# A last tile of 490 nodes cut into 250 and 240, the 250 made inside the last round of edges

## The chip, the cores and the metric

One NeuronCore of one Trainium2 chip. The metric is the device time in microseconds (us) of one launch of the whole program; lower is better. Its engines work beside each other and meet at semaphores: TensorE (PE; PEld is its weight load), VectorE (DVE), ScalarE (ACT), GpSimd (POOL) and SyncE (SP, which here only issues transfers).

## The reference

A graph network of two layers on 6250 nodes of 128 features and 100000 edges of 8 types. The edges are sorted by target, and the targets crowd at the low nodes:

```python
dst = minimum((6250 * uniform(100000) ** 2).astype(int32), 49999)   # then sorted
h = relu(layernorm(x))
h = relu(h @ proj_w.T + proj_b)
for l in range(2):
    trans = einsum('nh,tdh->tnd', h, edge_W[l])          # 8 products of every node
    agg = segment_sum(trans[edge_type, src], dst)        # sums over the edges by target
    gi, gh = agg @ wih.T + bih, h @ whh.T + bhh          # each cut into r, z, n
    r, z = sigmoid(gi_r + gh_r), sigmoid(gi_z + gh_z)
    n = tanh(gi_n + r * gh_n)
    h = relu((1 - z) * n + z * h)
return x + h @ out_w.T + out_b
```

## The kernel before

**Start.** The nodes lie in tiles of 480 (`TILE`), each in four chunks of 120 rows; twelve such tiles (`LATE` is 12) and a last one of 490, five chunks of 98. SP loads x in seven transfers and one for the last tile. DVE takes the statistics of the rows in three parts (`statistics`, `variances`, `scales`), with the square root on ScalarE between (`deviations`); POOL normalizes (`normalize`); PE turns the rows and projects; ScalarE and DVE make the state `hT` (feature by node, float32) and a table of the rows in three bfloat16 parts that add up to the float32 value, by `first_part`, `left`, `second_part` and `last_part`. SP stores the table. Ahead of the first part's square root both ScalarE (line 743) and DVE (line 1395) wait for four transfers of biases, of which the out bias, `outb`, is the last.

**Edges.** The edges are cut into 49 rounds of 16 groups of 128. A head of the rounds goes by a matrix of counts and is not touched here. In every other round POOL gathers the table's rows of the sources (line 635, one gather a group), four batches of four groups; DVE makes one-hot codes of type and target within a window (`one_hots`); PE sums rows by code (`sum_by_code`, line 1159), ScalarE copies the sums (lines 857 and 880), PE multiplies by the eight type weights (`by_type`, line 1167), and DVE adds the windows to `acc` (`add_windows`, line 1740), which holds the sums by feature and node. The last round, 48, has a short fourth batch; its last two batches share one product (`end_types`, line 1253).

**Nodes inside the rounds.** As the edges are sorted, a tile's sums are whole before the edges end. A schedule, computed on DVE from the least target of each later round (`schedule`, line 1574), says in which round a tile begins, at most one a round and none in the last. Each engine reads it (`round_tile`) and carries the tile's pieces under a condition (`piece`): the gate products on PE (`gate`, line 1053; line 1059 waits for the tile before), the sigmoids and tanh on ScalarE (lines 784, 788, 792), the state's products and sums on DVE (`before_tanh`, `new_state`), the turn to rows on PE (line 1078, or line 1080 with the output weights in layer 1), and for layer 0 the three parts of the new table rows: cast (line 805), subtraction (line 1519, `left_rows`), cast (line 809), subtraction (line 1534), then SP's store. Layer 1 has only the addition of x (line 1525) and the store of the output. Each engine takes its work in the order of the program; in a round DVE does `left_rows` and `last_part` after the one-hots of the fourth batch.

**End of a layer.** After the last round each engine passes a condition, `If(first < LATE)`: its body, which is executed only where the schedule did not get through all twelve tiles or the edges need another pass, is long (all rounds once more and a loop over the tiles left). Then comes the tile of 490 by itself, with banks of its own. In the last round PE has already multiplied its state by the weights of r and z (`end_gates_h`); the product of hn (`end_gate_hn`) and those on `acc` come behind the condition. In layer 1 `before_tanh` first adds the out bias to x (line 1483).

## Time and profile before

| | us |
|---|---|
| median of 3 runs (lowest, highest) | 1636.12 (1635.45, 1638.14) |
| the profiled execution | 1632.83 |
| its span, first to last instruction | 1630.9 |
| busy PE, POOL, DVE, ACT | 1408.7, 1192.2, 802.0, 497.2 |
| mean granted clock of PE | 0.957 |

The span is what the profiler saw between the first and the last instruction; busy times are sums over an engine's instructions, and they overlap. The chain of waits follows the work that ended last back to what released it.

### The profile page before, as it was taken

The page shows a single profiled execution, that of the slowest core. Times are in us where ns is not written, and L with a number is a line of the kernel's source. Part 1 is how long each engine was busy: PE and PEld are TensorE (multiplying, and loading weights), DVE is VectorE, ACT ScalarE, POOL GpSimd, SP SyncE. Part 2 cuts the span into 40 slices and gives each one's busy share as a digit, 9 for nine tenths or more (in the row PEclk, how much of TensorE's full clock was granted, in tenths as well). Part 3 has the DMA queues.
Part 4 walks back from the last instruction along what each step waited for, and adds up shares of the span by engine and source line. Part 5 has one row for each costly group of instructions (what it writes and reads, how often), then busy time and mean ns, then how long its engine had stood idle before and what let it go on. Part 6 is the DMA issues. An engine that isn't in the chain of part 4 may idle for free.

```text
span 1630.9 us, 32387 instructions
## 1 busy us (share of the span) xinstructions
PE 1408.7 (86%) x10419; PEld 997.1 (61%) x10420; DVE 802.0 (49%) x3340; ACT 497.2 (30%) x946; POOL 1192.2 (73%) x1278
## 2 busy tenths in 40 slices
PE   6689998999998868988875999999999987898886
PEld 4456665666565646766653656656656555677765
DVE  7877372735442356566444223323624225555544
ACT  5353251716153123333221111111716212222222
POOL 7577777777777777777745777777777777777773
PEclk9799999999999989999897999999999988999989
DMA  7725849384754433333325898886354473333331
GB/s 167 193 79 158 274 132 302 102 280 131 251 183 112 132 87 96 96 95 95 95 60 178 277 308 280 302 264 181 80 164 113 129 175 102 90 97 89 89 86 50
DMA packets 183251, 251.84 MB, mean 154 GB/s; under 512 B 24302, under 2 KB 156555, under 8 KB 183115
## 3 DMA queue, kind: packets, MB, share of 16 engines
q0 software_dynamic: 58176, 119.22, 26.5%
q1 hardware_dynamic: 122948, 130.73, 25.8%
q8 instruction: 78, 1.28, 0.3%
q10 hardware_dynamic: 1991, 0.13, 0.1%
q14 instruction: 58, 0.48, 0.1%
HBM read 211.87 MB, written 38.12 MB: 153 GB/s over the span
## 4 chain that ended last, share of the span: by engine, by line
PE 35%; POOL 30%; issue 13%; DVE 9%; DMA 9%; ACT 2%; DVEq 2%; ACTq 0%; SPq 0%; POOLq 0%
POOL gath L635 30%; PE ps L1116 6%; PE ps L1093 6%; PE ps L1188 5%; PE ps L1053 5%; DMA gath<-node_table,srcT 5%; PE ps L1180 4%; PE ps L1167 3%; PE ps L1159 3%; DMA blocks<-node_table 2%; DMA kept_counts<-counts 2%; DVE acc L1760 1%; DVE work L1618 1%; DVE acc L1740 1%; ACT counts L832 1%
## 5 line engine op out<-in xcount | busy, mean ns | idle before, releaser
L635 POOL DMA_INDIRECT gath<-node_table,srcT x1212 | 1157.5, 955 | 406.7 <-issue 360.0
L1760 DVE TENSOR_TENSOR acc<-ps,acc 128x16 f32 x864 | 150.6, 174 | 549.5 <-PE ps L1188 425.2
L1116 PE MATMUL ps<-counts,blocks 128*128 128x504 f16 (+3 forms) x1764 | 388.8, 372 | 10.3 <-DMA blocks<-node_table 9.6
L894 ACT COPY sums_sb<-ps 128x512 f32<-128x512 f32 x216 | 126.2, 585 | 610.4 <-PE ps L1180 592.5
L1116 PEld LDWEIGHTS ps<-counts,blocks 128*128 128x128 bf16 x1764 | 168.3, 98 | 182.2 <-DMA blocks<-node_table 17.9
L1180 PE MATMUL ps<-onehot,gath 128*128 128x128 bf16 x2592 | 185.3, 223 | 61.8 <-DMA gath<-node_table,srcT 55.8
L1180 PEld LDWEIGHTS ps<-onehot,gath 128*128 128x128 bf16 x2592 | 164.1, 100 | 105.1 <-DMA gath<-node_table,srcT 71.0
L1188 PE MATMUL ps<-sums_sb,wT 128*128 128x128 f32 x1728 | 219.9, 282 | 9.3 <-ACT sums_sb L894 9.3
L1188 PEld LDWEIGHTS ps<-sums_sb,wT 128*128 128x128 f32 x1728 | 209.6, 196 | 18.1 <-ACT sums_sb L894 11.3
L1093 PE MATMUL ps<-work 128*128 128x392 bf16 x983 | 193.8, 331 | 22.1 <-DVE work L1618 9.8
L832 ACT CAST counts<-ps 128x392 f16<-128x392 f32 x429 | 186.3, 497 | 65.1 <-PE ps L1093 53.1
L1167 PEld LDWEIGHTS ps<-sums_sb,wT 128*128 128x128 f32 x1344 | 162.2, 198 | 17.6 <-issue 11.2
L1697 DVE TENSOR_SCALAR onehot<-iota_n,narrow_code 128x132 bf16<-128x132 bf16 x864 | 172.1, 272 | 0.1
L1167 PE MATMUL ps<-sums_sb,wT 128*128 128x96 f32 x1344 | 165.3, 280 | 7.5 <-ACT sums_sb L880 5.5
L1093 PEld LDWEIGHTS ps<-work 128*128 128x128 bf16 x983 | 86.1, 98 | 110.1 <-issue 48.6
L1740 DVE TENSOR_TENSOR acc<-ps,acc 128x24 f32 x348 | 63.6, 183 | 181.9 <-PE ps L1167 129.6
L1159 PE MATMUL ps<-onehot,gath 128*128 128x192 bf16 x1044 | 106.5, 257 | 35.2 <-DMA gath<-node_table,srcT 26.9
L1159 PEld LDWEIGHTS ps<-onehot,gath 128*128 128x128 bf16 x1044 | 92.4, 102 | 60.4 <-issue 40.7
L1053 PE MATMUL ps<-hT,wT 128*128 (+1 forms) x156 | 89.2, 659 | 22.7 <-DVE work L1519 10.2
L857 ACT COPY sums_sb<-ps 128x768 f32<-128x768 f32 x80 | 62.8, 797 | 145.9 <-PE ps L1159 126.4
L1616 DVE TENSOR_SCALAR work<-iota_h,lo_place 128x384 bf16<-128x384 f16 (+8 forms) x192 | 91.5, 477 | 14.6 <-PE ps L1093 14.3
L1662 DVE TENSOR_SCALAR onehot<-iota_b,code 128x192 bf16<-128x192 bf16 x352 | 85.1, 305 | 0.0
(201 smaller groups left out, 795.8 us busy)
## 6 DMA issues: line engine op xcount, KB each, us to landing
blocks<-node_table SPq DMA_DIRECT2D x84, 672.0 KB, 5.3
kept_counts<-counts SPq DMA_DIRECT2D x28, 882.0 KB, 8.2
counts<-kept_counts SPq DMA_DIRECT2D x28, 882.0 KB, 8.4
gath<-node_table,srcT POOLq DMA_INDIRECT x1212
node_table<-gath SPq DMA_DIRECT2D x12, 360.0 KB, 3.6
node_table<-work SPq DMA_DIRECT2D x12, 360.0 KB
counts<-in_x_dram SPq DMA_DIRECT2D x1, 2880.0 KB
out_dram<-counts SPq DMA_DIRECT2D x12, 240.0 KB
```

Source lines behind the costliest of these rows:

```text
L635: nc.gpsimd.indirect_dma_start(out=gath[:, b, j, :], out_offset=None, in_=tables[l], in_offset=bass.IndirectOffsetOnAxis(ap=index, axis=0) ...
L832: act.copy(counts[:, :, at:at + T], unit_ps[u % 3].rearrange("p (a t) -> p a t", t=T)) \
L894: act.copy(n_sb[:, b // 2, b % 2 * BG:(b % 2 + 1) * BG, :], narrow_sums[b % 2]) \
L1053: last = nc.tensor.matmul(to[:, 0:columns(i)], wT[:, w + (s - 1) * G3 + g, :], of[:, cols], start=start and at == part[0], stop=stop and a ...
L1093: last = nc.tensor.matmul(unit_ps[u % 3], hot_lo[:, at:at + GE], hot_hi[:, g % HI_SPACE, :], start=(g == COUNTED[u][0]), stop=(g == COUNTE ...
L1116: last = nc.tensor.matmul(head_ps[:, 0:COLS[share]], blocks[:, j % 2, at, part * H:(part + 1) * H], counts[:, a, 0:COLS[share]], start=(i ...
L1159: last = nc.tensor.matmul(sums[b % 2][:, j // 2, j % 2, :], gath[:, place, j, part * H:(part + 1) * H], onehot[:, b, j, :], start=(part == ...
L1167: last = nc.tensor.matmul(win_ps[b % 2][:, 0:groups * WIN].rearrange("p (g w) -> p g w", g=groups), wT[:, W_EDGE + l * T + t, :], s_sb[:, ...
L1180: last = nc.tensor.matmul(narrow_sums[b % 2][:, j, :], gath[:, i % PLACES, j, part * H:(part + 1) * H], onehot[:, b, j, 0:NCODES], start=( ...
L1188: last = nc.tensor.matmul(narrow_ps[q].rearrange("p (g w) -> p g w", g=2 * BG), wT[:, W_EDGE + l * T + t, :], n_sb[:, q, :, t * NARROW:(t ...
L1697: last = nc.vector.tensor_scalar(onehot[:, b, j, 0:NCODES_MADE], iota_n[:, :, 0:NCODES_MADE // CODE_ROWS], narrow_code[:, ds(group - HEADS ...
L1760: nc.vector.tensor_tensor(win, narrow_ps[q][:, g * NARROW:(g + 1) * NARROW], win, ALU.add) \
```

## The change

The last tile is cut in two. `MID` has 250 nodes (two chunks of 125), `END` 240 (two chunks of 120); there are fourteen tiles and 52 chunks of rows instead of thirteen and 53, and one transfer more wherever x, the tables or the output are moved by tile. The schedule may begin `MID`, and only `MID`, in the last round, if all twelve tiles have begun before. Its pieces stand in `last_round` of each engine. `END` works in the second half of the work tiles (columns 256 and up) and of the table's staging tile, so that it waits for nothing of `MID`'s. All three products of `END`'s state, hn too, stand in the last round, behind the copy of the third batch's sums. The condition behind the round is turned: `If(first > LATE)` holds the last tile, and the long body is in its `Else`, where both tiles are made one after the other. The out bias of `END` is added in the last round. In the rounds before (the wide ones, `one_round`) `left_rows` comes ahead of the fourth batch's one-hots. At the start ScalarE waits for the biases after the first two square roots and DVE after the second part's variances; the third square root comes one tile earlier in ScalarE's order.

```diff
-NODE_ROWS, END_ROWS = 120, 98
+NODE_ROWS, MID_ROWS, END_ROWS = 120, 125, 120
+MID_COLS, END_COLS = MID_ROWS * MID_CHUNKS, END_ROWS * END_CHUNKS
...
+def in_work(t, i):
+    at = of_tile(i, 0, 0, HALF)
+    return t[:, at:at + columns(i)]
...
-        end_r, end_in, end_hn, end_z = (ps[:, b, 0:END_COLS] for b in (6, 3, 5, 7))
+        end_r, end_in, end_hn, end_z = (ps[:, b, 0:END_COLS] for b in (3, 0, 1, 5))
...  # ScalarE
-            act.wait_ge(bias_in, 64)
             deviations(0)
             relu_yT(0)
             deviations(1)
+            act.wait_ge(bias_in, 64)
...
-                if i == STAT_TILES + 1:
+                if i == STAT_TILES:
                     deviations(2)
...  # ScalarE, last round, after the copy of batch b
+                        if begin is not None and b == 0:
+                            piece(act, begin, gates_mid, l + 1)
+                        elif begin is not None and b == 1:
+                            piece(act, begin, gate_z, l + 1, MID)
+                        elif begin is not None and b == 2:
+                            piece(act, begin, new_h, l + 1, MID)
+                        elif begin is not None and l + 1 < L:
+                            piece(act, begin, new_rows, l + 1, MID)
...  # PE, last round
                     sum_by_code(k, places[0][0], 0, places[0][1])
+                    if begin is not None:
+                        piece(pe, begin, gates_mid, k, l + 1)
                     by_type(k, 0)
                     sum_by_code(k, places[1][0], 1, places[1][1])
-                    if begun is not None:
-                        pe.wait_ge(st[l + 1]["rem_done" if l + 1 < L else "out_done"], begun + 1)
-                        end_gates_h()
+                    if begin is not None:
+                        piece(pe, begin, gate_z, l + 1, MID)
                     by_type(k, 1)
                     sum_by_code(k, places[2][0], 2, places[2][1])
+                    if begin is not None:
+                        pe.wait_ge(es[l]["acc_added"], (k + 4) * BG)
+                        pe.wait_ge(es[l]["sums_copied"], k + 5)
+                        end_gates_h()
                     sum_by_code(k, places[3][0] - 16 * (BG - LAST_GROUPS), 3, places[3][1], LAST_GROUPS)
+                    if begin is not None:
+                        piece(pe, begin, to_rows, l + 1, MID)
                     end_types(k)
...
-                with pe.If(first < LATE):
-                    gate(s, 0, end_r, LATE, "h", start=False)
+                with pe.If(first > LATE):
+                    last_tile(s)
+                with pe.Else():
...  # DVE, start
             step(statistics(*NORM_PARTS[0]))
             variances(0)
+            scales(0)
+            step(statistics(*NORM_PARTS[1]))
+            variances(1)
             dve.wait_ge(bias_in, 64)
...  # DVE, schedule
-                step(nc.vector.tensor_copy(may_end[:, MAY:ROUNDS - 1], ones_row[:, 0:ROUNDS - 1 - MAY]))
+                step(nc.vector.tensor_copy(may_end[:, MAY:], ones_row[:, 0:ROUNDS - MAY]))
...
+                step(nc.vector.tensor_scalar(ended[:, 0:ROUNDS - 1], ended[:, 0:ROUNDS - 1], float(LATE), None, ALU.min))
                 step(nc.vector.tensor_tensor_scan(count[:], may_end[:], ended[:], 0.0, ALU.add, ALU.min))
+                step(nc.vector.scalar_tensor_tensor(out=count[:, ROUNDS - 1:], in0=count[:, ROUNDS - 1:], scalar=float(LATE),
+                                                    in1=count[:, ROUNDS - 2:ROUNDS - 1], op0=ALU.is_gt, op1=ALU.add))
...  # DVE, wide rounds
                         add_windows(k, g0, b)
+                        if b == 3:
+                            piece(dve, begin, left_rows, l + 1, tile)
                         one_hots(g0 + ROUND, b)
...
-                        elif b == 3:
-                            piece(dve, begin, state_parts, l + 1, tile)
+                        elif b == 3 and l + 1 < L:
+                            piece(dve, begin, last_part, l + 1, tile)
...  # DVE, last round
+                def new_state_mid(s):
+                    new_state(s, MID)
+                    add_out_bias(s, END)
...
+                        if begin is not None and b == 0:
+                            piece(dve, begin, before_tanh, l + 1, MID)
+                        elif begin is not None and b == 2:
+                            piece(dve, begin, new_state_mid, l + 1)
+                            piece(dve, begin, left_rows, l + 1, MID)
```

## Rows read from the trace of the kernel before

**Rows 1.** Page, the chain that ended last: shares of the span by engine.

```profile
PE 35%; POOL 30%; issue 13%; DVE 9%; DMA 9%; ACT 2%; DVEq 2%; ACTq 0%; SPq 0%; POOLq 0%
```

**Rows 2.** Chain in order of time, end of the span: start, us, what.

```profile
1606.99 3.30 DMA gath<-node_table,srcT
...
1611.57 2.24 PE ps L1253 x16
...
1615.96 3.05 issue
1619.02 0.07 DVE counts L1483
...
1619.76 0.73 DVE work L1491
```

**Rows 3.** Timeline, last rounds and tail of layer 1.

```profile
1600.14 1.14 DVE L1740 TENSOR_TENSOR acc<-ps,acc 128x24 f32 x4 [0.20 <-issue]
...
1606.21 1.92 PE L1167 MATMUL ps<-sums_sb,wT 128*128 128x96 f32 x16
...
1617.50 0.67 ACT L784 ACTIVATE work<-ps,brz 128x490 f32<-128x490 f32 x1 [5.98 <-PE ps L1053]
...
1624.65 2.45 PE L1080 MATMUL ps<-wT,work 128*98 128x128 f32 x10 [5.55 <-ACT work L800]
1627.14 0.82 DVE L1525 TENSOR_TENSOR counts<-ps,counts 98x640 f32<-98x640 f32 x1 [3.19 <-PE ps L1080]
```

**Rows 4.** Chain in order of time, end of layer 0.

```profile
849.08 2.81 issue
...
861.40 3.90 DMA node_table<-work
```

**Rows 5.** Groups by line and shape: busy, mean ns of one, idle before.

```profile
L1508 DVE TENSOR_TENSOR work<-work 128x480 f32<-128x480 f32 x24 | 16.0, 665 | 0.8
...
L883 ACT COPY sums_sb<-ps 128x384 f32<-128x384 f32 x2 | 1.0, 482 | 1.1 <-PE ps L1159 1.1
```

**Rows 6.** Timeline, the start.

```profile
9.35 0.17 DVE L1370 TENSOR_TENSOR blocks<-blocks 120x12 f32<-120x12 f32 x1
...
11.34 0.21 ACT L717 ACTIVATE blocks<-blocks 120x12 f32<-120x12 f32 x1 [3.62 <-DMA outb<-in_L_gnn_out_b_dram]
...
28.77 10.74 POOL L613 TENSOR_SCALAR blocks<-counts,blocks 120x128 f32<-120x128 f32 x25 [1.76 <-DVE blocks L1381]
...
45.77 0.69 ACT L730 CAST gath<-ps 98x640 bf16<-98x640 f32 x1 [0.65 <-PE ps L978]
```

**Rows 7.** Timeline, last rounds of layer 0: start, us, engine line, operation, count, idle before.

```profile
830.28 1.13 DVE L1740 TENSOR_TENSOR acc<-ps,acc 128x24 f32 x4 [0.20 <-issue]
...
832.26 0.68 DVE L1519 TENSOR_TENSOR work<-ps,work 120x512 f32<-120x512 f32 x1
...
833.50 0.79 ACT L880 COPY sums_sb<-ps 128x768 f32<-128x768 f32 x1
...
834.34 3.18 PE L1167 MATMUL ps<-sums_sb,wT 128*128 128x96 f32 x16 [4.65 <-ACT sums_sb L880]
...
844.68 2.23 PE L1253 MATMUL ps<-sums_sb,wT 128*128 128x144 f32 x16 [0.78 <-ACT sums_sb L883]
...
849.35 2.63 PE L1053 MATMUL ps<-acc,wT 128*128 128x490 f32 x6
```

**Rows 8.** Stretches: length, busy PE, PEld, DVE, ACT, POOL, PE clock, DMA.

```profile
826.00:830.00 4.00, 3.69 (x37) 3.45 (x35) 3.38 (x12) 1.19 (x2) 3.09 (x4) 1.00 0.26 69
830.00:834.00 4.00, 0.00 (x0) 0.00 (x0) 2.71 (x11) 1.03 (x2) 3.09 (x4) 1.00 0.34 89
834.00:838.00 4.00, 3.66 (x21) 3.62 (x22) 0.52 (x3) 0.29 (x1) 3.06 (x4) 0.62 0.63 161
```

More of the change, by code:

```diff
@@ L413, in rows_ps @@
             b = (4, 5, 0, 1)[i % 4]
[L414 removed]
+            return chunks_in(ps[:, b:b + 1], i)
         def grows_ps(i):
[L418 removed]
+            return chunks_in(ps[:, 6:7], i)
         def tab0(i):
@@ L442, in first_tile @@
             _, (_, tile) = nc.values_load_multi_w_load_instructions(
-                sched[0:1, ROUNDS, :], engines=(kind,), min_val=0, max_val=LATE,
-                skip_runtime_bounds_check_because="the schedule counts tiles up to LATE at most")
+                sched[0:1, ROUNDS, :], engines=(kind,), min_val=0, max_val=LATE + 1,
+                skip_runtime_bounds_check_because="the schedule counts tiles up to LATE, and MID after all of them")
             return tile
@@ L924, in _, with own_gates @@
                         last_round(p)
-                    with act.Fori(first, LATE) as i:
+                    def own_gates(i):
                         gate_r(l + 1, i, own_r)
@@ L984, in left @@
                 p = rows_of(i)
-                for lo in range(0, chunks_of(i), TC):
-                    hi = min(lo + TC, chunks_of(i))
-                    last = nc.tensor.matmul(rows_ps(i)[:, lo:hi], flip[0:p, 0:p], tab0(i)[:, lo:hi, 0:H], start=False, stop=True,
-                                            skip_group_check=True)
-                last.then_inc(st[0]["rem_done"], 1)
+                nc.tensor.matmul(rows_ps(i), flip[0:p, 0:p], tab0(i)[:, :, 0:H], start=False, stop=True,
+                                 skip_group_check=True).then_inc(st[0]["rem_done"], 1)
             turn_y(0)
@@ L1311, in _, with own_gates @@
                     pe.wait_ge(head_added, added_after(l))
-                    with pe.Fori(first, LATE) as i:
+                    def own_gates(i):
                         gate(s, 0, own_r, i, "hi").then_inc(st[s]["r_ready"], 1)
@@ L1356, in statistics @@
                         q = X_CUTS.index(c)
-                        dve.wait_ge(x_in[q], 16 if X_CUTS[q + 1] < CHUNKS else 32)
-                    p = rows_of(min(c // TC, LATE))
+                        dve.wait_ge(x_in[q], 16 if X_CUTS[q + 1] < CHUNKS else 48)
+                    p = rows_of(max(i for i in range(TILES) if first_chunk(i) <= c))
                     last = nc.vector.bn_stats(stats[0:p, c, :], x_sb[0:p, c, :])
@@ L1486, in before_tanh @@
             def before_tanh(s, i, hn_bank=hn_ps, in_bank=in_ps):
-                add_out_bias(s, i)
+                if not (isinstance(i, int) and i == END):
+                    add_out_bias(s, i)
                 dve.wait_ge(st[s]["hn_ready"], i + 1)
                 dve.wait_ge(st[s]["r_done"], i + 1)
-                nc.vector.scalar_tensor_tensor(out=tg[:, 0:columns(i)], in0=hn_bank[:, 0:columns(i)], scalar=bias[:, 6 + 3 * s:7 + 3 * s], in1=rg[:, 0:columns(i)],
+                nc.vector.scalar_tensor_tensor(out=in_work(tg, i), in0=hn_bank[:, 0:columns(i)], scalar=bias[:, 6 + 3 * s:7 + 3 * s], in1=in_work(rg, i),
                                                op0=ALU.add, op1=ALU.mult).then_inc(st[s]["t_mul"], 1)
@@ L1807, in last_round, with last_tile @@
                     dve.sem_inc(sem_l["acc_added"], BG - LAST_GROUPS)
+                    if begin is not None and l + 1 < L:
+                        piece(dve, begin, last_part, l + 1, MID)
+                def last_tile(s):
+                    before_tanh(s, END, end_hn, end_in)
+                    new_state(s, END)
+                    state_parts(s, END)
                 for n in first_rounds(l):
@@ L1824, in _ @@
                     one_round(0, n)
-                last_round(0)
+                begin, _ = round_tile(dve, mybir.EngineType.DVE, ROUNDS - 1)
+                last_round(0, begin)
                 s = l + 1
-                with dve.If(first < LATE):
+                with dve.If(first > LATE):
+                    last_tile(s)
+                with dve.Else():
                     dve.wait_ge(sem_l["acc_added"], (BATCHES + 2) * BG)
@@ L1843, in _, with own_tile @@
                         dve.sem_inc(edges_done, 1)
-                    with dve.Fori(first, LATE) as i:
+                    def own_tile(i):
                         before_tanh(s, i, own_hn, own_in)
```

233 lines of the change are left out of this document (129 added, 104 removed).

## The prediction

> **What bounds the kernel now.** I read the chain of waits on the page first: half of the span is PE and POOL [rows 1], because most of it is rounds paced by gathers. The change touches none of these; it touches the ends of the two layers and the first 50 us. So I read the chain in order of time there. At the end of the span the last gather lands, the last type products run (1611.57 to 1613.81) and DVE adds six windows; its conditional branch goes by at 1615.90 and 3.05 us pass in which it waits for nothing that the profile shows. Then it adds the output bias (0.82 us, of which the chain shows what it hands on) and starts the first product of the last tile at 1619.76 [rows 2]. ScalarE had begun the sigmoid that this product needs at 1617.50 and took 0.67 us [rows 3], so 1.6 us of the tail are DVE's own: the gap and the bias. Layer 0 ends alike: a gap of 2.81 us at the same branch, and at the end a store of the new rows that takes 3.90 us before gathers can start [rows 4]. From the branch (1615.96 and 849.08) to the last DVE result it is 12.0 us in layer 1 (1627.14 + 0.82) and 12.3 us in layer 0 (to 861.40, where the store goes out). Nothing runs beside these tails but the tile itself, so a microsecond there is a microsecond of span.
>
> **The tail with 240 columns.** Prices by size: a DVE operation on two tensors is 0.665 us for 480 columns [rows 5] and 0.17 for 12 [rows 6], so 0.41 for 240. A ScalarE copy is 0.48 for 384 and 0.80 for 768 [rows 5, 7], 0.82 ns a column, so a 0.67 us sigmoid of 490 becomes 0.46. PE's six passes of 490 columns took 2.63 us [rows 7], 0.44 each and 0.88 for a gate's product, so 0.43 for 240. From the last addition: 0.25 to PE's start, 0.60 to the sigmoid, 0.46 for it, 0.05 and 0.46 for the first product (a fused form, a little dearer), 0.51 for the addition with its gap, then on DVE 0.52, 0.31, 0.51, 0.44 for the four state operations (tanh, about 0.5, ends beside the first two), 0.45 for the relu: 4.56 us. Layer 1 then needs two chunks on PE (ten passes of 0.245 took 2.45 us [rows 3], four take 1.0) and 0.43 for the last addition: 6.05 us against 12.0, **a gain of 5.95**. Layer 0 needs two transposes (0.55), two casts and two subtractions for the parts of the table (0.42, 0.45, 0.43, 0.47): 6.9 against 12.3, **a gain of 5.4**, and a store of half the bytes; of its 3.90 us I take 0.5 off (bounds 0 and 1.95). These gains hold the removed gap of DVE (worth about 1.4 to 1.8 a layer, for then the sigmoid is late next), the bias (0.82 us, layer 1 only, now added inside the last round) and the product on h (0.88 us, now before the end of the additions).
>
> **What the last round pays for it.** The 250 columns are six gate products of 0.45 us, 2.7 us on PE, and three products on h for the last tile, 1.3 us, where two of 490 stood. I follow PE through the round.
> Layer 1: the gates wait for the rows of tile 11, which DVE now makes before its one-hots, so after the additions that end at 1601.28 [rows 3] plus 0.7: 1602.1. r and hn end at 1603.45; the sigmoid lets the i product go at 1603.65, done 1604.1; types 1.92 [rows 3], 1606.0; sums 1.15, 1607.2; z 0.9, which covers the copy of the sums, 1608.1; types, 1610.0; sums, 1611.2. The h products wait for the copy of those sums (0.80), since one of their banks is the sums' own: 1612.0 to 1613.3. Last sums 0.68, 1614.0; copy 0.48 and gaps, 1614.6, with the two chunks of the 250 on PE in that copy's time. Before, the last type products began at 1611.57 [rows 2]: **3.0 later**. The gathers give no cover beyond 1610.3, when the last one landed.
> Layer 0 has a stall to give back. There ScalarE's second cast of tile 11 waited for DVE's subtraction at 832.26, which stood behind four one-hots; the copy of the round's first sums stood behind the cast, to 833.50, and PE ran nothing from 830 to 834 [rows 7]. Its next types took 3.18 us instead of 1.92: the clock was granted at 0.62 in that stretch, between 2.4 and 1.2 GHz, after that idle, and at 1.00 in the stretch before it [rows 8]. Now the subtraction follows the additions (830.28 + 1.13 [rows 7]), ends at 832.1, and the gates start at 832.2: r at the low clock 1.8, hn and the sigmoid to 834.7, i to 835.2, types to 837.4, sums 838.5, z 839.4, types 841.3, sums 842.5, copy 843.3, h products 844.6, last sums 845.3, copy 845.9. Before: 844.68 [rows 7], so **1.2 later**. Bounds for both layers: nothing if the copies hide more, and all of the added work and waits bare, 2.7 + 1.3 + 0.8 + 0.6 = 5.4, if nothing is given back.
> DVE and ScalarE carry the 250 in the pieces' gaps. Queued behind each wait: DVE's six additions stand behind its rows of the 250, done by 1615.2 while the types end at 1616.9; ScalarE's copy of the second sums stands behind the tanh, ready two microseconds earlier. Other rounds of layer 0 also get the subtraction earlier and those of layer 1 the one-hots later; there PE waits for gathers, so 0.
>
> **The start.** The deviation of part 0 and the sums of biases stood at 11.34 behind the out bias, 3.62 us idle on ScalarE; the variance was done at 9.52 [rows 6]. Waiting later frees 1.8 us of the chain to the normalizing of the last part, which began on POOL at 28.77 [rows 6]; next late are the loads of x, one DMA more in SP's queue ahead of those of dst, and what PE does per tile. I keep 1.4. The last tile's drain is shorter by halves of operations like the 0.69 us cast [rows 6], against one more tile in the pipeline: 0.9. Sum 2.3, bounds 0 and 3.8. The schedule has three more small operations on DVE in a stretch where it is on the chain: three of some 0.2 us are minus 0.4 with what the memset hides (bounds 0 and minus 0.7). Full clearing of the statistics, the wider flip and the extra stores on SP lie in waits for x and for the tables: 0.
>
> **Where code is loaded.** The trace shows both gaps right behind the branch past a body that is not executed; falling in should have none. The Trainium skill (Runtime: NRT & Kernel Launch, section Instruction fetch mechanics) says that instructions are streamed strictly in order and a taken branch out of the window stalls for a fetch; so it foretells that the jump is still paid, past the other body, behind the tile. By that rule the gap stands after DVE's last result. By the rows: in layer 0, 3 us there precede one-hots that wait for a store and a gather anyway, 0. In layer 1 DVE would be free at 1624.5 + 3.05 = 1627.6, and the last store, issued at 1625.0, ends the span 2.9 us later as it does now (1627.96 to 1630.9), at 1627.9 with the closing barrier in it, for which DVE is needed some 0.4 before that: 0.1 at most.
>
> **Sum.** 5.4 + 0.5 - 1.2 in layer 0, 5.95 - 3.0 in layer 1, 2.3 - 0.4 at the start: 9.6 us. The profiled execution took 1632.8 us (span 1630.9), which becomes 1623.2; it ran 3.3 under the median of the three runs, 1636.1, and to that I apply the same gain: **1626.5 us**.
>
> **Rivals.**
> The code gap stays (chance 0.12): fetching waits where the body is fallen into, or at one of the new conditions in the last round. For: rows 2 and 4 show only a gap, not what it loads, and the last round grows. Against: it sits at the branch in both layers. DVE then starts 3.0 instead of 1.36 after its last addition: 1.7 a layer, 3.4 in all, 1629.9.
> The last round gives nothing back (0.15): both layers pay the full 5.4. For: three engines now hand the tile over in order within one round, PE's clock already fell there. Against: the copies' waits into which z and the rows go. 4.2 and 2.4 more: 1633.1.
> ScalarE holds the sums (0.06): its queue is in order, and copies of the second and third sums stand behind tanh and relu of the 250, which stand behind DVE. Rows 7 have exactly that stall in the kernel before: 4.6 us of PE idle and 1.3 of slow types, 5.9. Twice in each layer it is 11.8, less the 5.9 that a tail gains, 5.9 a layer; less 1.9 from the start, +9.9: 1646, **slower**. It decides from some 3.5 us of stall a hold. Against: by the times above tanh is ready two microseconds before its copy's turn, and the relu 0.7 before.
> The 250 are not begun in the round (0.04): the schedule begins them only if no edge left reaches below node 6010. By the reference the target at the quantile 98304/100000 is 6250 x 0.983^2, about 6040, so I expect it. Otherwise both tiles follow the taken branch one after the other: 3.05 + 2 x 6.9 - 12.3 = 4.5 and 3.05 + 2 x 6.05 - 12.0 = 3.1, less 1.9, +5.7: 1641.8.
>
> **Chances.** The forecast has 0.63 and its own range, 1622 to 1630. Some 0.2% (3.3 us, 1632.8) is what a measurement of this kernel can tell from no change. Faster: the forecast 0.63, the gap 0.12 and half of the second rival, 0.82; within: the other half and a start that gains nothing with it, 0.10; slower: 0.08 by the last two and little else. The range reaches from 1620.5 (last round free, start at 3.8) to 1633.1.
>
> **What would show it.** In the trace after: no gap between the last window's addition and the first product of the last tile, and a sigmoid that is the last to end ahead of it; the last type products some 3 us later against the gathers in layer 1 and 1 in layer 0; PE's idle before the first types of layer 0's last round cut to half; the deviation at about 9.6; from the last addition to the store 7 and 6 us; a DVE gap behind its last instruction. A gap inside the tail, or type products over 5 us late, proves the forecast wrong.

## The result, and the profile after

The changed kernel takes 1630.86 us (median of 11 runs, 1628.67 to 1636.2), the one before 1636.12 in the same series: a ratio of 0.9973, 95% interval 0.9962 to 0.9984. So it is faster by 5.3 us by the medians and by 4.4 us by the ratio, where 9.6 were forecast. The profiled execution took 1630.02 us for 1632.83, its span 1628.2 for 1630.9. The two differ by less than the medians do, since the one before ran 3.3 us under its median and the one after 0.8.

Of the chain of waits that ended last, the shares by engine, as in [rows 1]:

```profile
POOL 40%; PE 28%; issue 15%; DMA 7%; DVE 6%; ACT 2%; DVEq 1%; SPq 0%; ACTq 0%; PEldq 0%; POOLq 0%
```

POOL has taken PE's place. Its gathers follow each other every 1.25 us (0.95 of work and 0.30 of issue), so the last gather of a layer follows the first one after nearly the same time in both kernels, and what the start gains or loses stays to the end. (Over all thirteen traces of this document that time lies between 781.7 and 785.3 us in layer 0 and between 740.5 and 744.0 in layer 1, so the end of a single trace shows a gain only to within some 3 or 4 us.) I therefore split both spans at the gathers. Each number is a difference of two starts or ends in the timelines (us); "last add" is the end of VectorE's last addition of windows in the layer.

| stretch | before | after | change | forecast |
|---|---|---|---|---|
| start to the first gather | 54.91 | 57.98 | +3.07 | -1.9 |
| first to last gather, layer 0 | 783.37 | 783.24 | -0.13 | 0 |
| last gather to last add, layer 0 | 10.79 | 14.15 | +3.36 | +1.2 |
| last add to the first gather of layer 1 | 17.13 | 10.14 | -6.99 | -5.9 |
| first to last gather, layer 1 | 740.79 | 740.46 | -0.33 | 0 |
| last gather to last add, layer 1 | 8.96 | 12.18 | +3.22 | +3.0 |
| last add to the end of the span | 14.95 | 10.05 | -4.90 | -5.95 |
| sum | 1630.9 | 1628.2 | -2.70 | -9.55 |

5.0 of the missing 6.9 us lie ahead of the first gather, 2.2 in the last round of layer 0. First the start. The timeline of POOL (start, us, operation, and in brackets the idle time before it with what ended it), before:

```profile
54.91 1.21 POOL L635 DMA_INDIRECT gath<-node_table,srcT  x1 [11.13 <-DMA node_table<-gath]
```

and after:

```profile
28.53 2.59 POOL L646 TENSOR_SCALAR blocks<-counts,blocks 120x128 f32<-120x128 f32 x6 [2.61 <-DVE blocks L1445]
...
57.98 1.14 POOL L668 DMA_INDIRECT gath<-node_table,srcT  x1 [12.76 <-DMA node_table<-gath]
```

Both first gathers wait for a store of the table. VectorE's last operation on the table's rows, which that store waits for, before and after:

```profile
46.99 1.59 DVE L1391 TENSOR_TENSOR gath<-ps,gath 120x512 bf16<-120x512 f32 x2 [1.14 <-ACT gath L734]
```

```profile
46.27 2.25 DVE L1455 TENSOR_TENSOR gath<-ps,gath 120x512 bf16<-120x512 f32 x4
```

It ends at 48.58 before and at 48.52 after, so what is computed gained 0.06 us. From there to the first gather it takes 6.33 us before and 9.46 after: 3.13 us more. The list of DMA issues after (KB each, median us to landing) shows the stores:

```profile
node_table<-gath SPq DMA_DIRECT2D x12, 360.0 KB, 3.9
...
node_table<-gath SPq DMA_DIRECT2D x1, 187.5 KB
...
node_table<-gath SPq DMA_DIRECT2D x1, 180.0 KB, 7.4
```

The last store has half the bytes of a usual one and lands in nearly twice its time, behind that of the tile with 125 rows. The list gives no landing for the store of 187.5 KB itself.

ScalarE at the start, after: the first deviation comes 1.5 us earlier than in [rows 6], near the forecast; but the normalizing of the last part (28.53, above) only 0.24 us earlier, and ScalarE now waits at the third root (24.67).

```profile
9.84 0.21 ACT L750 ACTIVATE blocks<-blocks 125x12 f32<-125x12 f32 x1 [2.54 <-DVE blocks L1434]
...
24.67 0.22 ACT L750 ACTIVATE blocks<-blocks 125x24 f32<-125x24 f32 x1 [1.33 <-DVE blocks L1434]
```

Last rounds and tail of layer 0, which answer [rows 4] and [rows 7]: the start of the round before the last on TensorE before, then TensorE and VectorE after.

```profile
813.09 1.17 PE L1159 MATMUL ps<-onehot,gath 128*128 128x192 bf16 x12 [2.88 <-DMA gath<-node_table,srcT]
814.09 1.00 PE L1053 MATMUL ps<-hT,wT 128*128 x2
```

```profile
816.20 2.10 PE L1208 MATMUL ps<-onehot,gath 128*128 128x192 bf16 x12 [3.11 <-DMA gath<-node_table,srcT]
818.10 1.72 PE L1102 MATMUL ps<-hT,wT 128*128 x2
...
836.98 1.17 PE L1102 MATMUL ps<-hT,wT 128*128 128x250 f32 x2 [2.55 <-DVE work L1584]
...
850.60 2.23 PE L1302 MATMUL ps<-sums_sb,wT 128*128 128x144 f32 x16 [0.32 <-ACT sums_sb L918]
```

```profile
856.70 0.47 DVE L1556 SCALAR_TENSOR_TENSOR work<-ps,bias,work 128x240 f32<-128x240 f32 x1 [0.85 <-ACT work L815]
...
861.97 0.43 DVE L1599 TENSOR_TENSOR work<-work 120x256 bf16<-120x256 f32 x1 [0.47 <-ACT work L840]
865.28 0.06 DVE L1773 MEMSET woff<- 128x1 f32 x1 [2.88 <-issue]
```

The gap of 2.81 us ahead of the tail is gone: the first product waits for ScalarE's sigmoid. A gap of 2.88 us now stands behind VectorE's last result, beside the store. Granted clock of these rounds and of the end, which answers [rows 8] (stretch and length, then busy time of PE, PEld, DVE, ACT, POOL, the clock, DMA share, GB/s):

```profile
816.00:820.00 4.00, 3.80 (x15) 2.73 (x16) 0.00 (x0) 0.80 (x1) 3.03 (x4) 0.57 0.32 78
...
1620.00:1624.00 4.00, 1.30 (x4) 0.63 (x3) 2.33 (x6) 1.25 (x3) 0.00 (x0) 0.50 0.00 0
```

The tail of layer 1 on the chain in order of time, which answers [rows 2] and [rows 3]: no gap, but six products of 2.76 us.

```profile
1611.25 1.45 PE ps L1102 x6
...
1613.83 2.17 PE ps L1302 x16
...
1618.20 2.76 PE ps L1102 x6
1620.96 0.02 issue
1620.98 0.47 ACT work L819
...
1624.89 0.42 DVE counts L1590
```

### The profile page after: what moved, and what is told of

Read it like the earlier page. It is cut to its first block, busy times and chain, and to the rows that moved or that the text cites. A ratio compares the mean times of both kernels' runs of the same rounds, so it can differ in the third digit from the quotient of the medians.

```text
span 1628.2 us, 32541 instructions
## 1 busy us (share of the span) xinstructions
PE 1414.6 (87%) x10440; PEld 1004.8 (62%) x10441; DVE 804.9 (49%) x3362; ACT 500.1 (31%) x959; POOL 1191.3 (73%) x1277
## 4 chain that ended last, share of the span: by engine, by line
POOL 40%; PE 28%; issue 15%; DMA 7%; DVE 6%; ACT 2%; DVEq 1%; SPq 0%; ACTq 0%; PEldq 0%; POOLq 0%
POOL gath L668 39%; PE ps L1165 6%; PE ps L1142 6%; PE ps L1237 5%; PE ps L1229 4%; PE ps L1102 3%; DMA blocks<-node_table 2%; DMA gath<-node_table,srcT 2%; DMA kept_counts<-counts 2%; PE ps L1216 1%; PE ps L1208 1%; DVE work L1687 1%; ACT counts L863 1%; DVE acc L1829 1%; DMA counts<-in_x_dram 1%
## 5 line engine op out<-in xcount | busy, mean ns | idle before, releaser
L1216 PEld LDWEIGHTS ps<-sums_sb,wT 128*128 128x128 f32 x1344 | 160.4, 196 | 11.7 <-issue 10.7
L1102 PE MATMUL ps<-hT,wT 128*128 (+2 forms) x168 | 91.1, 632 | 23.2 <-DVE work L1584 10.5
L1102 PE MATMUL ps<-acc,wT 128*128 (+2 forms) x168 | 84.8, 594 | 4.9 <-DVE acc L1809 4.8
```

Source lines behind the costliest of these rows:

```text
L1102: last = nc.tensor.matmul(to[:, 0:columns(i)], wT[:, w + (s - 1) * G3 + g, :], of[:, cols], start=start and at == part[0], stop=stop and a ...
L1216: last = nc.tensor.matmul(win_ps[b % 2][:, 0:groups * WIN].rearrange("p (g w) -> p g w", g=groups), wT[:, W_EDGE + l * T + t, :], s_sb[:, ...
```

## The experiments

My theory of the missing 5 us at the start: the row count 125 makes the store slow that the first gather waits for. Its rival: one tile and one store more, and the new order, make the start longer whatever the rows. For the last round: the order in which TensorE's queue, and then ScalarE's, holds the new work, against gathers and the clock.

### The base: the changed kernel with its loaded tile number bounded

```diff
-            return begin, tile
+            return begin, nc.s_assert_within(eng.snap(tile & 31), 0, LATE - 1, ...)
```

> The changed kernel, with the tile number that the engines load bounded by one more register operation a round (the base of what follows). Both theories: nothing moves, 1630.9 us within 1.5; first gather of layer 0 about 58.0 us into the profiled span, the last table store of the start landing 7 us or more after its issue.

1629.8 us, ratio 0.9971 (0.9961 to 0.9981) to the kernel before; first gather at 56.79 us, last store of the start landed after 7.1 us. The bound, which every kernel below has too, costs nothing that shows. The series below ran on different chips, so times are compared by their ratio to the kernel before in the same series.

### The rows of the two tiles

Three kernels change nothing but the rows of partitions of the two tiles (nodes are twice that):

```diff
-NODE_ROWS, MID_ROWS, END_ROWS = 120, 125, 120
+NODE_ROWS, MID_ROWS, END_ROWS = 120, 128, 117     # r128
+NODE_ROWS, MID_ROWS, END_ROWS = 120, 127, 118     # r127
+NODE_ROWS, MID_ROWS, END_ROWS = 120, 120, 125     # swap
```

> The tile made in the last round has 128 rows of partitions (256 nodes), the last one 117 (234). Theory A (the 125 rows' transfers run on few of the 16 DMA engines, so the table of the start is complete late, and the whole stream of gathers begins late): the last store lands in under 5 us, the first gather starts about 55 us in, median about 1628 us, 3 below the base. Rival B (one more tile in the pipeline of the start, one more store, other order of square roots and biases): first gather stays at 57 to 59 us, median 1630 to 1632 us.

> The two tiles have 127 and 118 rows: the same number of tiles, bytes and instructions, but a row count that, by theory A, leaves the store on one or two DMA engines. From the trace of the changed kernel, a usual store of 480 row pieces (32 for each of 15 engines) lands in 3.9 us, so some 60 ns a piece beyond 2 us: 254 pieces on one engine are 15 us. Theory A: first gather 10 us or more later than the base, and the store between the layers late too: median 1640 to 1665 us. Rival B: as the base, 1630 to 1632 us.

> The last round's tile has 120 rows (240 nodes), the last tile 125 (250): the uneven row count moves to the last tile. Theory A: the last store of the start is the slow one itself, first gather 57 to 59 us in; between the layers the last store, which the next layer waits for, takes 1 us or more longer than the base's: median 1631 to 1634 us. Rival B: 1630 to 1632 us, the store between the layers as the base's.

| rows (tile of the round, last tile) | first gather | last add to first gather of layer 1 | last add to end | median | ratio to the kernel before (95%) |
|---|---|---|---|---|---|
| base: 125, 120 | 56.79 | 10.15 | 9.92 | 1629.8 | 0.9971 (0.9961 to 0.9981) |
| r128: 128, 117 | 53.62 | 10.34 | 9.44 | 1626.83 | 0.9952 (0.9939 to 0.9965) |
| r127: 127, 118 | 72.98 | 15.82 | 11.72 | 1652.85 | 1.0107 (1.0092 to 1.0122) |
| swap: 120, 125 | 56.51 | 11.89 | 9.90 | 1632.55 | 0.9989 (0.9980 to 0.9997) |

The same tiles, instructions and nearly the same bytes, and the time moves from 1627 to 1653 us with the row counts. Theory A holds and B is out. The swapped kernel shows the order in the queue: the 180 KB store of the tile of 120 rows lands in 4.8 us there, where it goes ahead of the one of 125 rows, and in 7.1 to 7.4 us in the base and in the changed kernel, where it goes behind it. With 127 and 118 rows POOL sits 21.5 us on the store:

```profile
72.98 1.52 POOL L668 DMA_INDIRECT gath<-node_table,srcT  x1 [21.53 <-DMA node_table<-gath]
```

and its stretches, while POOL waits for those stores, show the DMA share (last column but one; 1.00 would be sixteen engines, so one engine is 0.06):

```profile
60.00:64.00 4.00, 4.00 (x66) 3.29 (x66) 2.38 (x9) 0.00 (x0) 0.00 (x0) 0.57 0.09 27
64.00:68.00 4.00, 1.02 (x5) 0.50 (x2) 3.17 (x9) 0.00 (x0) 0.00 (x0) 0.50 0.12 39
```

0.09 and 0.12 of sixteen are one and a half to two engines at work, at 27 and 39 GB/s. Not all of the 19 us by which this gather is late are the stores. The loads of x for the two tiles are slow with these rows too: SP is at the issue of the two for 11.41 us (2.96 with 128 and 117 rows), and VectorE waits for x:

```profile
29.16 2.42 DVE L1423 BATCH_NORM_STATS2 blocks<-counts 120x6 f32<-120x128 f32 x12 [7.25 <-DMA counts<-in_x_dram]
```

VectorE's last operation on the table ends at 54.76 us here and at 47.08 with 128 rows, so 7.7 us come from ahead of the stores; from there to the gather it is 18.22 for 6.54, so 11.7 come from the stores. With 125 and 120 rows the loads cost nothing at that point (48.52 and 47.60), and the stretch is 9.46 and 9.19 us in the two runs (7.98 with the 125 rows in the last tile); in the five runs with 128 rows and the order of the start as in the change it is 6.10 to 6.54. With 128 rows the store of 192 KB lands in 5.2 us (I had expected under 5 for the last store, of 175.5 KB, for which the list gives no landing) and the gather follows:

```profile
53.62 1.14 POOL L668 DMA_INDIRECT gath<-node_table,srcT  x1 [9.85 <-DMA node_table<-gath]
```

The Trainium skill (DMA: Bandwidth & Descriptors, section Why a DMA increments its semaphore by 16 and not by 1) has the rule: a transfer is spread over the largest number of engines, up to 16, that divides the size of its slowest dimension on both sides; 127 partitions run on one. By it 125 rows have 5 engines, 128 sixteen, 117 thirteen, 127 one, 118 two, 120 fifteen, and the order of the runs agrees with that; that it isn't odd against even is seen from 117, as odd as 125 and fast. The 98 rows of the last tile before had fourteen. No view here counts the engines of a single transfer; the DMA share with 127 and 118 rows is the nearest to it. In the swapped kernel the slow store is the one that layer 1 waits for: 11.89 us from the last add to the gather for 10.15.

### The order of the start, undone

On the kernel of 128 and 117 rows: biases awaited ahead of the first root and added ahead of the scales on VectorE, third root one tile later.

```diff
 # ScalarE
+            act.wait_ge(bias_in, 64)
             deviations(0)
             relu_yT(0)
             deviations(1)
-            act.wait_ge(bias_in, 64)
...
-                if i == STAT_TILES:
+                if i == STAT_TILES + 1:
                     deviations(2)
 # VectorE: the wait and the two sums of biases, above scales(0) again
```

> The kernel of 128 and 117 rows, with the order of the start as before the change: both engines wait for the biases ahead of the first square root, VectorE adds them ahead of the scales, the third square root one tile later. The prediction priced this order at 2.3 us (bounds 0 and 3.8). Theory A (the late start was the store alone, and the new order does give about 1.3 us: 54.91 in the kernel before to 53.62 with 128 rows): first gather at 55 to 56 us, median about 1628.5 us, 1 to 2 above the kernel of 128 rows. Rival B (the order gives nothing, since the gathers wait for the last store): first gather within 0.5 us of 53.6, median within 0.7 of 1626.8 us.

Ratio 0.9949 (0.9935 to 0.9963), as with the new order (0.9952, and 0.9950 in a repeat); first gather at 54.25 us. Five runs with 128 rows and the new order (two of the same kernel, and three of the kernels below that leave the start alone) have 53.62, 54.62, 55.21, 53.04 and 53.08, mean 53.9. B is right: the new order is worth 0.3 us with a scatter of 1. The scatter lies ahead of the stores: VectorE's last operation on the table ends between 46.91 and 48.99 in the five, mean 47.66, and at 47.41 in the old order. Where its head start goes stands in the timelines of POOL. The old order:

```profile
19.79 6.97 POOL L646 TENSOR_SCALAR blocks<-counts,blocks 120x128 f32<-120x128 f32 x16 [0.77 <-DVE blocks L1445]
...
29.08 2.18 POOL L646 TENSOR_SCALAR blocks<-counts,blocks 120x128 f32<-120x128 f32 x5 [1.44 <-DVE blocks L1445]
```

The new order (repeat of the kernel of 128 rows):

```profile
17.73 6.91 POOL L646 TENSOR_SCALAR blocks<-counts,blocks 120x128 f32<-120x128 f32 x16 [1.38 <-DVE blocks L1445]
...
28.36 3.02 POOL L646 TENSOR_SCALAR blocks<-counts,blocks 120x128 f32<-120x128 f32 x7 [2.79 <-DVE blocks L1445]
```

Two microseconds ahead in the second part, 0.7 in the third. ScalarE tells why: the root, moved one tile up, comes before its variances and holds the queue for 1.96 us,

```profile
24.51 0.22 ACT L750 ACTIVATE blocks<-blocks 128x24 f32<-128x24 f32 x1 [1.96 <-DVE blocks L1434]
24.64 0.57 ACT L761 CAST gath<-ps 120x512 bf16<-120x512 f32 x1
25.10 0.66 ACT L769 ACTIVATE hT<-ps,bias 128x480 f32<-128x480 f32 x1
25.66 0.59 ACT L765 CAST gath<-ps 120x512 bf16<-120x512 f32 x1
```

and VectorE's scales for the third part stand behind an operation that waits for the last of these casts (26.28 to 26.97).

### The third root alone, one tile later

The same kernel, biases awaited late, but the root where it was before the change.

```diff
-                if i == STAT_TILES:
+                if i == STAT_TILES + 1:
                     deviations(2)
```

> The kernel of 128 and 117 rows, with the third square root one tile later on ScalarE again (the biases stay awaited late). Theory A (the new start gains 2.4 us at the first tile, 14.2 for 16.6, and gives them back at the third root: ScalarE waits 2.09 us for the variances with it, all of its queue behind, so the last part of the first tile and the scales behind it on VectorE come at 27.3 us in either order): ScalarE doesn't wait there, GpSimd's normalization goes on at about 27.1 us for 28.75, first gather 1 to 2 us earlier, median 1 to 2 us below the kernel of 128 rows. Rival B (what comes out of the start is set by TensorE and ScalarE's pace over the fourteen tiles, not by that wait): normalization earlier or not, the first gather within 0.5 us of the kernel of 128 rows, no difference that can be measured.

The repeat of the kernel of 128 rows, which stands beside it in this series:

> The kernel of 128 and 117 rows once more, so that the three beside it are compared on the same chip: its ratio to the kernel before 0.995, as in the first series; first gather 53 to 55.5 us in.

The repeat: 1625.68 us, ratio 0.9950 (0.9934 to 0.9965), first gather 54.62. With the root one tile later: 1624.51, 0.9944 (0.9926 to 0.9961), first gather 51.20. POOL and ScalarE:

```profile
26.75 4.31 POOL L646 TENSOR_SCALAR blocks<-counts,blocks 120x128 f32<-120x128 f32 x10 [1.00 <-DVE blocks L1445]
```

```profile
24.68 0.23 ACT L750 ACTIVATE blocks<-blocks 128x24 f32<-128x24 f32 x1
```

ScalarE doesn't wait, the third part goes on 1.6 us earlier, VectorE's last operation on the table ends at 45.07, 2.6 us ahead of the mean of the five, and the first gather starts 3.4 us earlier than beside it, 2.7 earlier than the mean of the five, more than the 1 to 2 expected. The mechanism of A is shown by the traces. The timed ratio, 0.0006 lower, doesn't tell it from no gain by itself: its interval is nearly six times as wide. So the change held a good step (late biases) and, with it, one that ate it.

### The branch turned back

The kernel of 128 and 117 rows, the long body again in the branch past which the program jumps, on all three engines.

```diff
-                with dve.If(first > LATE):
-                    last_tile(s)
-                with dve.Else():
+                with dve.If(first < LATE + 1):
                     ...
-                    last_tile(s)
+                last_tile(s)
```

> The kernel of 128 and 117 rows, with the branch turned back: the long code of further passes stands in the If that is not taken, the last tile behind it, as before the change. Theory A (prediction: VectorE has to jump ahead of its first operation of the tail, 1.5 to 1.8 us in each layer on the path): idle of 1.5 us or more before the first product of the tail that nothing in the profile releases, in both layers; from the last add to the end of the span 1 us or more longer in each layer; median about 1629 to 1630 us. Rival B (the jump lies beside the products of TensorE and the first sigmoid): under 0.5 us a layer, median 1626.5 to 1627.5 us.

Ratio 0.9970 (0.9957 to 0.9983), 0.002 above the kernel of 128 rows. ScalarE's first sigmoid and VectorE's first product in both tails (layer 0, then layer 1):

```profile
853.52 0.46 ACT L815 ACTIVATE work<-ps,brz 128x234 f32<-128x234 f32 x1 [4.03 <-PE ps L1100]
```

```profile
855.86 0.46 DVE L1552 SCALAR_TENSOR_TENSOR work<-ps,bias,work 128x234 f32<-128x234 f32 x1 [2.62 <-issue]
```

```profile
1620.49 0.46 ACT L815 ACTIVATE work<-ps,brz 128x234 f32<-128x234 f32 x1 [5.20 <-PE ps L1100]
```

```profile
1622.94 0.46 DVE L1552 SCALAR_TENSOR_TENSOR work<-ps,bias,work 128x234 f32<-128x234 f32 x1 [3.21 <-issue]
```

The sigmoids that these products need had ended at 853.98 and 1620.95; unturned, a product starts 0.1 after its sigmoid. So the jump costs 1.8 us in layer 0 and 1.9 in layer 1: A, and the "1.4 to 1.8 a layer" of the prediction. From the last add on, the gap is seen as 12.02 for 10.34 us in layer 0 and 10.47 for 9.44 in layer 1, where the kernel of 128 rows loses some of it to a low clock (2.41 us for the six products that took 1.42 in this run). This run's first gather was 0.6 to 1.6 us later than in the two runs of the kernel of 128 rows, for no reason in the edit, so not all of the 0.002 is the jump; the two intervals overlap, and it is the traces that show the jump, not the ratio.

### TensorE's order in the last round

The kernel of 128 and 117 rows; the products on h for the last tile and the rows of the round's tile stand behind the last type products.

```diff
-                    if begin is not None:
-                        pe.wait_ge(es[l]["acc_added"], (k + 4) * BG)
-                        pe.wait_ge(es[l]["sums_copied"], k + 5)
-                        end_gates_h()
                     sum_by_code(k, ..., 3, places[3][1], LAST_GROUPS)
+                    end_types(k)
                     if begin is not None:
                         piece(pe, begin, to_rows, l + 1, MID)
-                    end_types(k)
+                        end_gates_h()
 # VectorE: left_rows of the tile behind the additions of batch 3, not ahead of batch 2
```

> The kernel of 128 and 117 rows, with TensorE's products for the last tile from the old state (6) and the rows of the tile of the last round put behind the last window sums, and VectorE's work on those rows behind its adds. Theory A (the 3.2 us that the last round got longer are TensorE's own order: 1.0 us of waiting for a copy, 1.4 us of products and 0.4 to 0.6 us of rows ahead of the last sums, while TensorE then sits idle 2.2 us beside the adds): last gather to last add about 2 us shorter in each layer, the products in the adds' shadow, median 1622.5 to 1624 us. Rival B (the last round is set by the landing of the gathers or VectorE's adds, or what leaves the round turns up in the tail): under 0.5 us a layer, median 1626 to 1627 us.

Ratio 0.9944 (0.9929 to 0.9958), which the intervals don't tell from the kernel of 128 rows (0.9952). The stretch from the last gather wanders in layer 1 between kernels whose last round is the same: 12.24 with 128 rows, 13.49 with the old start, 10.92 with the branch turned back. No product of that round waits for a gather there, so this stretch depends on how far ahead the gathers are, and I measure from the start of ScalarE's copy of the third sums to the end of the last add: 7.81 us in both layers with 128 rows; here 7.23 in layer 1 and 8.39 in layer 0 (from the last gather 10.07 and 14.58, for 12.24 and 14.47). Layer 0 lost what layer 1 gained, against A. ScalarE and TensorE in layer 0:

```profile
844.55 0.80 ACT L915 COPY sums_sb<-ps 128x768 f32<-128x768 f32 x1 [2.54 <-PE ps L1208]
846.56 0.42 ACT L831 ACTIVATE work<-work 128x256 f32<-128x256 f32 x1 [1.21 <-DVE work L1570]
846.88 0.46 ACT L918 COPY sums_sb<-ps 128x384 f32<-128x384 f32 x1
```

```profile
843.36 1.65 PE L1208 MATMUL ps<-onehot,gath 128*128 128x192 bf16 x18
847.40 3.38 PE L1302 MATMUL ps<-sums_sb,wT 128*128 128x144 f32 x16 [2.39 <-ACT sums_sb L918]
```

The last sums were ready at 845.0; their copy stood behind the relu of the round's tile, which waited for VectorE, to 846.88, and the products came out of the idle at the low clock (granted 0.62 from 847.4 to 851.0), 3.38 for 2.23 us. A new wait took the place of the one removed.

### The relu behind the copy as well

```diff
-                        elif begin is not None and b == 2:
-                            piece(act, begin, new_h, l + 1, MID)
-                        elif begin is not None and l + 1 < L:
-                            piece(act, begin, new_rows, l + 1, MID)
+                        elif begin is not None and b == 3:
+                            piece(act, begin, state_rows, l + 1, MID)
```

> The run with TensorE's products behind the last window sums, and with ScalarE's relu of the last round's tile behind its copy of the last sums (it stood ahead of it: in layer 0 the copy came at 846.9 us, 1.9 after the sums). Theory A (that relu was the wait that took the place of the products in layer 0, where the order gave nothing): last gather to last add 12 to 13 us in layer 0 (14.5 in the kernel of 128 rows) and about 9 in layer 1 (12.2, and 10.1 without this step); median 4 to 5 us below the kernel of 128 rows. Rival B (TensorE's clock falls in the wait and takes back what the order gives): layer 0 stays at 14 us, median 1 to 3 us below.

1623.39 us, ratio 0.9932 (0.9917 to 0.9946), 2.3 us below the kernel of 128 rows beside it, where I expected 4 to 5. In layer 0 the copy now follows at 845.27 and the products at full clock:

```profile
845.81 2.23 PE L1300 MATMUL ps<-sums_sb,wT 128*128 128x144 f32 x16 [0.78 <-ACT sums_sb L918]
847.88 0.38 PE L1125 MATMUL ps<-ident,work 128*128 128x128 f32 x2
848.09 1.35 PE L1100 MATMUL ps<-hT,wT 128*128 128x234 f32 x6
850.25 1.45 PE L1100 MATMUL ps<-acc,wT 128*128 128x234 f32 x6 [0.80 <-DVE acc L1804]
```

From the copy of the third sums to the last add it is 5.61 us in layer 0 and 5.62 in layer 1: 2.2 a layer of what the last round had got longer were the order of two queues. In layer 0 the stretch is back at the 5.62 us that it had in the kernel before. From the last gather, layer 0 went to 12.29 as expected; layer 1 to 11.29 and not 9, which is the wandering of that stretch again.

### Both

> Both: products and relu behind the last sums, and the third square root one tile later. Theory A: the two add up, 5 to 7 us below the kernel of 128 rows, near 1621 us where the kernel before takes 1636. Rival B: as the run without the square root's step.

1621.09 us, ratio 0.9915 (0.9900 to 0.9929): 4.6 us below the kernel of 128 rows beside it, a little less than the 5 to 7 expected, and 13 us below the kernel before, more than twice the gain of the change as it was made. Beside the run without the square root's step it is 2.3 us lower, but their intervals overlap. First gather 51.76, copy of the third sums to the last add 5.62 in both layers.

## Why the prediction missed

The direction was right, and the whole range held the time (1630.86 in 1620.5 to 1633.1); the forecast's own, 1622 to 1630, did not. Step by step:

**The start: the step that failed.** The prediction priced it at 2.3 - 0.4 = 1.9 us of gain and said of "the extra stores on SP" that they "lie in waits for x and for the tables: 0". Measured, the first gather came 3.07 us later. The term that was put at nothing is the larger miss: from the last row of the table to the first gather it took 3.13 us more, with a store of 125 rows in the queue. The two runs with 125 rows have first gathers at 57.98 and 56.79, mean 57.4, against 53.9 with 128, and that stretch at 9.46 and 9.19 us against 6.10 to 6.54: **about 3 us are the row count**, by either measure and with a scatter of a half to one. I had followed the chain of computation to the normalizing of the last part; the row that counted was POOL's first gather, idle 11.13 us until a store of the table landed, and I did not ask what that store would become with a tile of 125 rows.

The rest of the step, the computed part, gave 0.06 for 1.9. Of the 2.3, 1.4 was for the late biases and 0.9 for a shorter drain of the last tile (the expectation of the run with the old order takes all 2.3 for the order, which is more than the prediction had for it). The new order as a whole gave 0.3: "next late" was not only x but the third root, which the change had moved ahead of its variances. With the root where it was, late biases bring the first gather 3.05 us ahead of the old order (51.20 for 54.25). The drain and the added operations of the schedule (-0.4) have no run of their own; the old order with 128 rows is 0.66 us ahead of the kernel before, near the 0.5 forecast for these two, but within the scatter.

**The last round of layer 0.** Forecast +1.2, measured +3.36 from the last gather to the last add. From the tile's first product to the last types it took 13.62 us (836.98 to 850.60), forecast 13.7 (832.2 to 845.9), and PE's idle ahead of it fell from 4.65 to 2.55, near the half that was forecast. What the step did not have is the round before: out of an idle of 3.11 us the sums and the first two products ran at a granted clock of 0.57, 2.10 and 1.72 us for 1.17 and 1.00 in the kernel before, which ran them at full clock after an idle of 2.88. That is 1.65 of the 2.2 missing; another 0.38 stands between the last types and the last add (4.77 us for 4.39). It is no accident of one trace: in all twelve traces of the changed kernel and its variants the first pair of products of that round takes 1.49 to 1.86 us, after idles of 2.99 to 3.90. So the step failed in its premise that the round would begin as it had; its own sum came true to 0.1 us.

**The last round of layer 1.** +3.0 forecast, +3.22 measured; the last types begin 7.80 us after the last gather for 4.58. Right in its pieces, with the h products at 1.45 for 1.3 and the wait for the copy 0.98. That the whole agrees to 0.2 us is in part luck: kernels with the same order of work in the last round have between 10.92 and 13.50 us here, for 12.18.

**The tails.** Layer 0: from the last add to the last part 7.03 us, forecast 6.9. The store then took 3.11 us to the gather, where 4.80 had stood, so 1.7 off for my 0.5, within my "bounds 0 and 1.95". Layer 1: 7.16 us to the last result, forecast 6.05. The difference is nearly all one term: the six products took 2.74 us at a clock of 0.50 and not 1.45, so the second sigmoid came 1.3 us late. Its price, about 0.43 a gate, was taken from rows at the full clock [rows 7]. In the three runs with a new order in the last round these products, of 234 columns, took 1.45 us and the tail 6.19 to 6.20, so the rest of this sum was right.

**The code gap.** Right: gone ahead of both tails, back behind VectorE's last result (2.88 us in layer 0, beside the store), 1.8 and 1.9 us when the branch is turned back, a little over the "1.4 to 1.8 a layer". That it is the loading of code is not shown; the runs show that it goes with the branch.

**The rivals.** None came true as put. "ScalarE holds the sums" did not happen in this kernel but turned up as soon as TensorE's order was mended, worth 1.5 us of a late copy and 1.15 of low clock, in layer 0 alone. The second rival's size for layer 0, 5.4 us, is about as far from the measured 3.36 as my 1.2, but its reason did not come true: PE's stall was given back as forecast, and the time was lost in the round before.

The account: 5.0 (start) + 2.2 (last round, layer 0) + 0.2 + 1.05 (clock in the last tail) - 1.1 (store) - 0.5 (gather streams) = 6.9 us between -9.55 and -2.70. This is of the two profiled executions; by the medians the miss is 4.3 us, so some 2.5 of the 6.9 belong to which executions were profiled, and no view says to which of these terms.

**Slips in the working.** PE and POOL have 65% of the chain in [rows 1], not half. The terms of layer 1's tail add up to 5.99 us, not 6.05, and the low end of the range, with what is named there, is 1620.8. Nothing hangs on these.

What stays open: why the clock was low in that round of layer 0 in all twelve traces and full in the one of the kernel before, and why the last rows of the table, and with them the first gathers, scatter by 2 us between kernels with the same start.

## What to carry to other kernels

Find the instruction that opens the long, evenly paced stretch and what releases it; a gain ahead of it counts only so far as it brings that release forward. When a tile is given another number of partitions, look at every transfer of it: a row count without a large divisor of at most 16 made a half-size store the one that all waited for, about 3 us here with 125 rows for 128; with 127 and 118 rows the stores cost 11.7 us and the loads of x another 7.7. When work is put into the middle of a round, place it behind the operation that the next engine waits for, in every queue at once; moved on one engine alone it can meet the same wait on another, as in layer 0 here.

## What the runs showed of the hardware that I had not expected

A store of 190 KB with 127 rows and one of 177 KB with 118 took the first gather from 6.5 us behind the last row of the table to 18.2, at a DMA share of 0.09 to 0.12; the loads of x of the same two tiles held VectorE for 7.25 us. One slow store holds up the next in its queue: 180 KB of 120 rows landed in 4.8 us ahead of a store of 125 rows and in 7.1 to 7.4 behind it. TensorE's clock: in the base the same idle of 2.21 us ahead of the same six products of 240 columns was followed by full clock in layer 0 and by half in layer 1:

```profile
853.75 1.48 PE L1102 MATMUL ps<-acc,wT 128*128 128x240 f32 x6 [2.21 <-DVE acc L1809]
```

```profile
1617.74 2.77 PE L1102 MATMUL ps<-acc,wT 128*128 128x240 f32 x6 [2.21 <-DVE acc L1809]
```

In the other runs the products of layer 1's tail took from 1.42 to 2.74 us. So the length of the last idle does not say by itself which of the two levels comes, and a price taken from rows at the full level needs a second one at half.
